# Four reorderings in the rounds of a four-stage transformer kernel

## The diff under test

Four items change places in the engines' queues; no instruction is added, removed or resized. In TensorE's queue (and ScalarE's, to match) the second placing of q, `put(t, 1)`, comes ahead of the first two pairs' scores, and the third pair's transposed scores come ahead of fc2's first half. In VectorE's queue the statistics of the MLP's norm come ahead of the first maxima, with the normalising right behind those maxima, and the gating of fc2's first result comes ahead of the side work's fourth piece. Since banks are taken in the order of TensorE's queue, the ring hands them out in the new order.

```diff
--- before.py
+++ after.py
@@ -855,10 +855,10 @@
                 if t is not None:
                     put(t, 0)
                     put(t, 4)
+                    put(t, 1)
                     scores(t, 0)
                     scores(t, 1)
                     beside(r, 0)
-                    put(t, 1)
                     put(t, 5)
                     put(t, 2)
                     by_feature(t, 2)
@@ -893,12 +893,12 @@
                 if t is not None:
                     scores_T(t, 0)
                     scores_T(t, 1)
+                    scores_T(t, 2)
                 if mlp and r < NU:
                     layer_fc2(m, 0)
                 if rot is not None:
                     rotate(rot, "xT")
                 if t is not None:
-                    scores_T(t, 2)
                     scores_T(t, 3)
                     beside(r, 3)
                     attend(t, 0)
@@ -1435,8 +1435,9 @@
                 if t is not None:
                     stacked(t, 0)
                     stacked(t, 4)
+                    stacked(t, 1)
                     beside(r, 0)
-                    for k in (1, 5, 2):
+                    for k in (5, 2):
                         stacked(t, k)
                     qk_high(t, 2)
                     beside(r, 1)
@@ -1875,15 +1876,15 @@
                     prologue_rest()
                     mods_of_layer(1)
                     mods_of_layer(2)
+                if m is not None:
+                    norm_stats(m, 1)
                 if t is not None:
                     maxima(t, 0)
                 if m is not None:
-                    norm_stats(m, 1)
+                    norm_x(m, 1)
                 if t is not None:
                     maxima(t, 1)
                     beside(r, 0)
-                if m is not None:
-                    norm_x(m, 1)
                 if t is not None:
                     maxima(t, 2)
                     beside_late(r, 0)
@@ -1923,12 +1924,12 @@
                     low_wp(r // NB)
                 if r in (NB - 1, 2 * NB - 1):
                     low_with_bias("qkv", layer_of(n), wqkv_lo, wqkv_raw, wqkv_hi, wqkv_c, wqkv_c_raw, o_tmp)
-                if t is not None:
-                    beside(r, 3)
                 if m is not None and m >= 2 * NB:
                     route_weights(m)
                 if mlp and r < NU:
                     gated(m, 1, 0, "fc2_0", tmp[2])
+                if t is not None:
+                    beside(r, 3)
                 if n is not None:
                     split_h(n, 0)
                 if t is not None:
```

## The program it belongs to

```python
def layer(x, c):                       # layers 0 and 1; 16 heads of 18
    sh1, sc1, g1, sh2, sc2, g2 = split(silu(c) @ W_ada + b_ada, 6)
    h = layernorm(x) * (1 + sc1) + sh1
    q, k, v = split_heads(h @ W_qkv + b_qkv)
    o = softmax(q @ k.T * 18 ** -0.5) @ v
    x = x + g1 * (o @ W_proj + b_proj)
    h = layernorm(x) * (1 + sc2) + sh2
    return x + g2 * (gelu(h @ W_fc1 + b_fc1) @ W_fc2 + b_fc2)   # hidden width 1152

U = qr(P)[0]; R = expm(skew(silu(c) @ W.T + b))                 # 288x64, 64x64
x = x + (x @ U @ R - x @ U) @ U.T
# layer 2: the same attention; then the top 2 of 4 experts by h @ w_gate,
# weighted by the softmax of their logits, take the place of the MLP
```

## The kernel as it stood

| | |
|---|---|
| median of three runs | 1883.66 us (1874.22 to 1886.56) |
| profiled execution, its own time | 1878.21 us |
| its span | 1876.4 us |
| PE busy | 1693.2 us (90%) |
| DVE busy | 1047.3 us (56%) |
| ACT busy | 861.7 us (46%) |
| POOL busy | 295.5 us (16%) |
| mean granted TensorE clock | 0.968 |

### Its profile

The page is one execution under the profiler, slowest core; times in us unless marked ns, Lnnn a source line. Parts: engine busy times, 40 slices in busy tenths (PEclk is TensorE's granted clock), DMA queues, the critical chain, the costliest instruction groups (busy, mean ns, idle before and its releaser), DMA issues.

```text
span 1876.4 us, 35583 instructions
## 1 busy us (share of the span) xinstructions
PE 1693.2 (90%) x14297; PEld 1448.0 (77%) x14297; DVE 1047.3 (56%) x2215; ACT 861.7 (46%) x1692; POOL 295.5 (16%) x673
## 2 busy tenths in 40 slices
PE   5988988989888888899899989999999799999999
PEld 4746767777767677777777777777788699999998
DVE  2256756677568766666556686556566444343333
ACT  1155455644464545355456544545544443343332
POOL 2032333334344434100000000000000000000000
PEclk9798999999999989899999989999999799999999
DMA  9300000000001100000001110000001340200000
GB/s 235 97 2 9 9 7 2 8 8 7 8 28 50 36 2 8 8 7 8 8 2 33 50 49 21 8 18 19 21 21 56 93 132 13 75 11 10 17 30 32
DMA packets 40880, 59.04 MB, mean 31 GB/s; under 512 B 5000, under 2 KB 34595, under 8 KB 40720
## 3 DMA queue, kind: packets, MB, share of 16 engines
q1 hardware_dynamic: 40720, 56.77, 10.9%
HBM read 48.88 MB, written 7.48 MB: 30 GB/s over the span
## 4 chain that ended last, share of the span: by engine, by line
PE 60%; DVE 22%; ACT 9%; issue 7%; POOL 1%; DMA 1%; SPq 0%; DVEq 0%; POOLq 0%; ACTq 0%
PE bank L443 22%; PE bank L781 14%; PE bank L755 4%; DVE mx L1767 4%; ACT pT L1389 4%; PE bank L462 3%; PE bank L726 3%; DVE inv L1773 2%; PE bank L657 2%; PE bank L711 2%; PE bank L692 2%; DVE o_lo L1788 2%; DVE qk_lo L1754 1%; DVE g_lo L1816 1%; PE bank L503 1%
## 5 line engine op out<-in xcount | busy, mean ns | idle before, releaser
L1816 DVE TENSOR_TENSOR g_lo<-gf,g_hi 128x512 fp32r<-128x512 f32 (+1 forms) x240 | 155.3, 656 | 296.4 <-ACT gf L1403 296.2
L1403 ACT ACTIVATE g_hi<-bank 128x512 fp32r<-128x512 f32 (+1 forms) x240 | 133.7, 557 | 354.0 <-PE bank L443 354.0
L1767 DVE TENSOR_REDUCE mx<-bank 128x2 f32<-128x512 f32 x384 | 243.5, 680 | 45.4 <-PE bank L692 45.3
L1389 ACT ACTIVATE pT<-bank 128x512 f32<-128x512 f32 x384 | 197.2, 615 | 46.4 <-PE bank L711 45.8
L1154 POOL TENSOR_TENSOR rstd<-var_eps,mhalf 128x2 f32<-128x2 f32 x48 | 37.8, 788 | 892.1 <-DVE var_eps L1725 892.1
L781 PE MATMUL bank<-w_hi,g_hi 128*128 128x288 f32 x576 | 172.8, 300 | 0.0
L781 PE MATMUL bank<-w_lo,g_hi 128*128 128x288 f32 x576 | 172.7, 300 | 0.0
L781 PE MATMUL bank<-w_hi,g_lo 128*128 128x288 f32 x576 | 172.3, 299 | 0.0
L1372 ACT ACTIVATE stack_q<-bank 119x512 fp32r<-119x512 f32 x96 | 57.2, 596 | 216.1 <-PE bank L657 216.0
L443 PE MATMUL bank<-h_hi,w_hi 128*128 128x256 f32 x432 | 132.3, 306 | 6.3 <-DVE h_c L1748 6.3
L1403 ACT ACTIVATE gf<-bank 128x512 f32<-128x512 f32 (+1 forms) x240 | 133.0, 554 | 0.0
(11 more groups left out here) (321 smaller groups left out, 4737.3 us busy)
## 6 DMA issues: line engine op xcount, KB each, us to landing
gates<-gate_rows SPq DMA_DIRECT2D x72, 144.0 KB, 3.2
w_raw<-in_L_cond_w SPq DMA_DIRECT2D x3, 1296.0 KB
w_raw<-in_L_cond_w SPq DMA_DIRECT2D x3, 1152.0 KB
x_raw<-in_L_cond_w SPq DMA_DIRECT2D x2, 1296.0 KB
x<-in_x SPq DMA_DIRECT2D x1, 2304.0 KB, 17.3
x_raw<-in_L_cond_w SPq DMA_DIRECT2D x2, 1152.0 KB
out_x<-x SPq DMA_DIRECT2D x8, 288.0 KB, 2.5
wrot<-in_L_cond_W SPq DMA_DIRECT2D x1, 2268.0 KB
```

The costliest lines, as they stand in the source:

```text
L1389: nc.scalar.activation(pT[:, g % 2, h % HG, :], d.t[:, :], ACT.Exp, scale=SCALE).then_inc(d.drained, 1)
L1403: last = nc.scalar.activation(dst[:, 2 * k:2 * k + n, :].rearrange("p m s -> p (m s)"), d.t[:, 0:n * S], ACT.Gelu_apprx_tanh)
L1767: v.tensor_reduce(mx[:, hd, p, :], d.t[:, :].rearrange("p (j s) -> p j s", j=TT), AX.X, ALU.max, negate=True)\
L1816: v.tensor_tensor(lo, f, f32(hi), ALU.subtract).then_inc(g_ready, 1)
```

## Timing with the edit

New time over old: 0.9761, so faster.

The kernel after takes 1836.53 us (1834.32 to 1837.59, four runs) against 1882.12 us for the kernel before on the same chip: the ratio is 0.9761, with a 95% interval of 0.9726 to 0.9796. That is 45 us less.

The account below looks back on a forecast made before the run. The prediction took TensorE's queue, busy 90% of the span, to bound the attention rounds. Four moves save 39 to 44 us; after a quarter to a third returns, about 31 us remain: 1853 us, range 1830 to 1876.

Parts of the forecast that it names:

- The filled wait before the scores: Each round's scores wait for placed stacks; moved placing fills about 0.45 us of each of 24 waits, some 11 us.
- The statistics: VectorE's statistics leave the run of maxima for idle time at the round's start, relieving a few bank waits, say 5 us.
- The gap before fc2: fc2's first half waits for g_lo; the third pair's transposed scores fill 0.6 us of each of 21 waits, some 13 us.
- The drain of fc2's bank: Transposed scores wait 15.7 us for VectorE to drain fc2's result; draining ahead of side work saves 10 to 15 us.
- A quarter to a third given back: That share of the gain returns as other waits, as TensorE reaches exponentials, row-maximum transfer and normalised outputs sooner.
- gross sum of 39 to 44 us: The four moves' savings together, before deducting what comes back as other waits.
- first two terms: Placing fills waits before the scores, some 11 us; third pair's transposed scores fill waits before fc2, some 13 us.
- The strongest way to the other side: Chains of exponentials, row-maximum transfer and outputs set the round, and side work is served later: nothing gained, 1890 us.

## Afterwards

### Why the prediction's range held, and which of its steps were wrong

The prediction was 1853 us, 31 us less, with a range of 1830 to 1876 us. The kernel after took 1836.53 us, 45 us less. The cause of the outcome is that TensorE's waits fell by 39.5 us (173.7 to 134.2 us in its list of waits) at nearly the same busy time and the same clock. Two moves brought it. The second placing of q and VectorE's statistics, moved together, took 22 us (ratio 0.9884). The third pair's transposed scores, moved alone ahead of fc2, took 19 us (ratio 0.9897). With both of these and without the early gating the kernel took 1836.23 us, as fast as with it.

- *The filled wait before the scores, 11 us.* The row was read rightly: 24 waits of 0.83 us, 20.1 us in all, became 9.0 us. The 0.45 us priced for four placing matmuls does not follow from the 0.73 us of eight scores, half of which is 0.37, but the measured 0.47 us is near it. But that this is a gain on its own was wrong. With the placing moved alone the kernel was 0.5% slower (1.0052, interval 1.0032 to 1.0072), and its waits came to the same sum (172.9 us against 173.7). The waits for qa, the matrix of the side work's QR, grew from 15.1 to 19.6 us in the rounds with side work, and those for xn, the normalised rows, from 13.9 to 21.4 us in the rounds without it, since VectorE's chain behind the scores was as long as ever. With the statistics moved too the gain stands. The 0.5% itself goes with a lower clock: at the same sum of waits TensorE's busy time was 1703.2 us against 1693.2.
- *The statistics, 5 us.* The size was too low, and the wait was another. The prediction had them relieve waits for banks that the maxima drain; with the statistics moved alone all waits for maxima went from 12.9 to 15.2 us. What fell was the wait for qa, from 15.1 to 8.7 us, and the kernel gained 10 us; together with the placing 22 us. The prediction did not have this joint worth. Nor did it have that VectorE's update of qa can collide with GpSimd: in four rounds the update took 1.37 to 1.40 us before and 0.46 to 0.58 us in the kernel after, and the wait for it fell by some 1.0 us each time, 4.0 of the 6.4 us by which the kernel after waits less for qa. No run takes the collision away by itself.
- *The gap before fc2, 13 us.* The wait for g_lo, the low part of fc1's output, fell from 17.5 to 12.0 us, 5.5 us. The term was mis-sized: the third pair is four matmuls, not the eight of the row, which were two pairs. Moreover two matmuls of 55 rows run side by side: eight take 0.74 us and twelve 0.98 us, so that four more fill 0.24 us and not 0.6. The Trainium skill, "TensorE: Matmul & The Clock Gate", section "Part 3: Packing small matmuls — row/col tiling", says that matmuls in different row groups of the array run concurrently; the trace agrees, as four placing matmuls of 108 rows fill 0.47 us (0.83 to 0.36) and these four of equal width 0.24 us.
- *The drain of fc2's bank, 10 to 15 us by the early gating.* The 15.7 us did go (0.2 us left), but it was credited to the wrong part. The early gating alone gave 0.8% (0.9922), yet in the whole change it gave nothing that could be seen (0.9759 without it, 0.9761 with it). The scores moved ahead of fc2 had cut the row to 3.6 us already, by taking two exponentials out of ScalarE's queue ahead of the side work and by moving fc2's result two banks on in the ring. This was 12 us that the prediction's term for those scores did not have, beside the 5 us that it had instead of 13.
- *A quarter to a third given back.* Less came back: 3.0 us for copied outputs, 3.0 us for all maxima and 0.7 us for exponentials. That is 6.7 us against 46.2 us by which the other rows fell, a seventh. The gross sum of 39 to 44 us was near the measured 45 us, and the deduction of a quarter to a third is most of what made the forecast 14 us too small. That the gross sum came out is in part luck, since its errors cancelled: too much for the gap before fc2, too little for the statistics.
- *Where the gain lies.* The prediction priced its first two terms, 24 of the 39 to 44 us, alike in all rounds. Most of the gain came where side work runs: rounds 2 to 11 became 36.2 us shorter of 620.2, the twelve behind them 10.0 of 651.1. The waits for qa and for fc2's bank exist only with side work. Against this the stretch ahead of them became 4.2 us longer (174.13 to 178.29 us) at a lower clock, 0.86 instead of 0.88. This is not a fixed cost of the change: in the whole change without the early gating that stretch took 172.01 us.
- *The strongest way to the other side* was that these chains, not the filled waits, set the round. This is what happened to the placing alone, and not to the whole, since the change also shortened the chains on VectorE and ScalarE. Its second half, that the gating ahead of the side work delays the next waits, showed little: with the gating moved alone the wait for qa was 16.1 us instead of 15.1.

Left open: why the kernel with the placing alone had a lower clock, how much of the joint gain of placing and statistics is the collision avoided, and how far the small rows that grew or shrank (the transfer of the maxima, 6.2 to 4.9 us) follow from one part or another.

### What to carry to other kernels

Filling a wait on the busiest engine can be worth nothing while the chain that ends the next wait is as long as before, as the placing alone showed; look at what that chain holds that could run elsewhere, and move both. One reordering can remove another one's wait, above all where buffers are handed out in queue order, so the parts of a change should be tried together and apart before each is credited with a row. Look too at what runs on the other engines when a moved instruction lands: here the same update took 0.48 or 1.39 us by what GpSimd did beside it. Before pricing a moved item by a row, count its instructions in the code: a row can merge two calls.

### What the runs showed of the hardware

In the kernel before, the spread between runs follows the granted clock: 18 runs went from a span of 1871.8 us at a mean clock of 0.971 to 1884.8 us at 0.957, though at 0.964 alone they went from 1873.5 to 1883.0 us. Not every kernel shows it: with placing and statistics moved together, a run at 0.959 took 1859.1 us and one at 0.965 took 1858.7.

With the placing alone the median clock was 0.955 against 0.964. In its profile (span 1884.7 against 1876.4 us, clock 0.959 against 0.968) the waits have the same sum as before, and TensorE's busy time is 1703.2 against 1693.2 us for the same 14297 matmuls. So its 0.5% goes with the clock and not with its waits. Of the 8.3 us between the two profiles 4.8 us lie between the copies of the row maxima in rounds 0 and 1, where the same 397 matmuls ran at 0.82 instead of 0.88 (before first, then this kernel, with two shorter stretches inside):

```profile
104.00:174.10 70.10, 58.27 (x397) 39.36 (x397) 43.65 (x85) 37.13 (x72) 19.63 (x50) 0.88 0.03 7
```

```profile
105.60:180.50 74.90, 63.33 (x397) 41.19 (x396) 43.63 (x85) 37.94 (x72) 19.17 (x50) 0.82 0.03 6
158.00:164.00 6.00, 1.42 (x9) 0.95 (x9) 5.93 (x15) 0.00 (x0) 1.86 (x5) 0.75 0.02 3
164.00:172.00 8.00, 7.86 (x35) 5.11 (x37) 5.03 (x11) 3.39 (x8) 3.99 (x11) 0.55 0.00 1
```

TensorE was busy for 1.42 us of six, and the eight us behind them ran at 0.55, close to the lower of its two levels (1.2 of 2.4 GHz, shown as 0.5).

Some VectorE instructions took two to four times as long as elsewhere beside certain GpSimd operations. The two g_lo subtractions that fc2 waits for, one 512 wide and one 256 wide, took 2.35 us together in four rounds with side work and 1.03 us in the round shown without it. It is the 256 wide one that stretched: 1.73 to 1.74 us in those four rounds, while GpSimd ran operations on 128x256 elements, and 0.41 to 0.42 us in the other 44 places. Six of these are in rounds with side work, with a GpSimd operation on 64x1 elements beside the subtraction:

```profile
474.58 2.35 DVE L1816 TENSOR_TENSOR g_lo<-gf,g_hi 128x512 fp32r<-128x512 f32 x2 [1.68 <-ACT gf L1403]
...
475.45 0.61 POOL L1214 TENSOR_TENSOR ex<-ex,under 128x256 f32<-128x256 f32 x1
476.03 0.61 POOL L1215 TENSOR_TENSOR ex<-ex,under 128x256 f32<-128x256 f32 x1
```

```profile
850.06 1.03 DVE L1816 TENSOR_TENSOR g_lo<-gf,g_hi 128x512 fp32r<-128x512 f32 x2 [1.58 <-ACT gf L1403]
```

The wait before fc2 is 1.66 us in the first round and 0.73 us in the second. The update of qa shows the same: 1.39 us in the kernel before (at 520.24), beside GpSimd's operations on 128x256 elements, and 0.48 us in the kernel after (at 505.19), where it started 0.40 us after the second of them. The subtraction that makes qk_lo, which reads one of its two inputs from a PSUM bank, took 0.67 us beside GpSimd's 128x512 operation, as it did elsewhere. The normalising of xn, which reads one tensor from SBUF, stretched as well, from 0.42 to 1.38 us (at 476.8, beside that operation). The Trainium skill, "SBUF — State Buffer", section "SBUF: two separate sides", says that VectorE with two SBUF inputs and GpSimd reading SBUF exclude each other on a shared pair of ports; the trace agrees with it for the subtraction and the update of qa, which read two inputs from SBUF, but no run here took GpSimd's work away to test it.
